# A fused multi-stage kernel on one core: its decoder stage rewritten on pairs of heads

## The chip, the core and the metric

The kernel runs on one core of a Trainium2 chip. The metric is device time in microseconds (us) of one execution, and the median of the runs is quoted. The engines are named as in the profile: PE is TensorE (PEld its weight loads), DVE VectorE, ACT ScalarE, POOL GpSimd, and SP the engine that issues the DMAs.

## The reference, cut to what matters

The kernel computes six layers one after the other. The change touches the fifth, a decoder of four layers on 8 batches of 256 tokens with 256 features, 16 heads of 64:

```python
for i in range(L):                                   # L = 4
    # _attention(_norm(x), encoder_outputs, dist, bias, ...)
    q = jnp.einsum('bfd,dnh->bfnh', x, Wq) * H ** (-0.5)
    k = jnp.einsum('btd,dnh->btnh', src, Wk)
    v = jnp.einsum('btd,dnh->btnh', src, Wv)
    logits = jnp.einsum('btnh,bfnh->bnft', k, q)
    logits = logits + bias + qs_bias[:, None]        # one 256 x 256 table per layer and batch
    w = jax.nn.softmax(logits, axis=-1)
    out = jnp.einsum('bnft,btnh->bfnh', w, v)
    y = jnp.einsum('bfnh,nhd->bfd', out, Wo)
    x = x + y
    y = jax.nn.relu(_norm(x) @ Wf1[i] + bf1[i]) @ Wf2[i] + bf2[i]
    x = x + y
```

All of it is in f32.

## The kernel before, in words

`build` calls seven stages one after the other (bias, scan, cross attention, first mixture of experts, linear attention, decoder, second mixture of experts). Between two stages every engine meets at a barrier. Each engine has its own instruction list, written out by hand, and waits on counters; nothing reorders it.

`decoder_stage` (line 1987) goes through 32 steps, one for each layer and batch, the layer in the outer place. The loop bodies of PE, ACT and DVE are unrolled over one step. In a step the 16 heads are worked through by `Heads.tensor`, `Heads.scalar` and `Heads.vector` (lines 229 to 353), at a distance of one head from stage to stage:

- PE computes the scores of head h (line 241: two matmuls, q stationary with 64 rows, k moving with 256 columns). Only the 64 rows of the array on which this head lies take part.
- DVE adds the bias table while it reads the scores out of PSUM (line 344), and takes the row maximum (line 348). ACT takes the exponential with the row sum beside it (line 302).
- PE turns the exponentials of head h-1 in four 128 x 128 transposes (line 252), ACT copies them out (line 311), and PE weighs the values for head h-2 (line 267: four matmuls, the turned probabilities stationary, v moving with 64 columns).
- DVE divides by the row sums after four heads at a time (`Heads.normalise`, lines 325 and 329). The result stands with tokens on the partitions, so PE has to turn it (line 217, 16 transposes a step) and ACT to copy it (line 290) before the output projection (line 225).

Everything else of a step stands between heads, in the dictionary `extra` of each engine (lines 2140 to 2215 for PE): the k, q and v projections of one group of four heads (lines 2077 and 2085), and for the step before (p = i - 1) the output projection, the layer norm and the feed-forward (lines 2110, 2120, 2122). A step's last heads, though, are drained inside the step: the loop over heads runs to 18, and only then does the next step's first projection begin.

DVE computes a layer norm in about 25 small instructions that wait for each other (`normalise`, lines 2293 to 2307). GpSimd does nothing in this stage. SP loads ctxT and the bias table for each step and the weights for each layer.

Of the kernel before, what the change touches and what calls it, by code (L numbers as in the profile page):

```python
# [1986 lines left out]
def decoder_stage(nc, x_in, bias_in, w, x_out):  # L1987
# [5 lines left out]
    STEPS = LAYERS * B  # L1993
    with ExitStack() as ctx:
# [17 lines left out]
        at = Heads(m, HD, HD, HD, HD ** -0.5, True)  # L2012
# [8 lines left out]

        chain = [m.counter(f"chain{n}", 17) for n in range(2)]
        added = m.counter("added", 1)
# [7 lines left out]
        step_done = m.counter("step_done", 1)  # L2031

        with nc.Block() as block:
            @block.sync
            def _(sp):
                started.open(sp)

                def load_step(i):


                    sp.wait_ge(*at.projected.at(0, i))
                    sp.dma_start(ctxT[:], w["ctxT"].rearrange("b (k p) s -> b p k s", p=P)[
                        bass.ds(i % B, 1)][0]).then_inc(ctx_loaded.sem, 16)
                    sp.wait_ge(*at.bias_added.at(0, i - 1))
                    sp.dma_start(bias[:, bass.ds(i % 2, 1)][:, 0], bias_in.rearrange("n (t p) s -> n p t s", p=P)[
                        bass.ds(i, 1)][0]).then_inc(bias_loaded.sem, 16)
# [8 lines left out]
                with sp.Fori(0, LAYERS) as l:  # L2055

                    sp.wait_ge(*at.projected.at(0, l * B))
                    load(((wk, "wk"), (wq, "wq"), (wv, "wv")), l, qkv_loaded)
                    load_step(l * B)
                    sp.wait_ge(*at.projected_out.at(0, l * B))  # L2060
# [10 lines left out]
            def _(pe):  # L2071
                def rows(weight, source):
                    def project(g, bank):
                        for mt in range(at.MT):
                            col = (g * at.MT + mt) * P
                            for k in range(DT):
                                last = pe.matmul(bank[:, mt, :], weight[:, k, col:col + P], source[:, k, :],  # L2077
                                                 start=(k == 0), stop=(k == DT - 1))
                        return last
                    return project  # L2080

                def values(g, bank):
                    for t in range(ST):
                        for k in range(DT):
                            last = pe.matmul(bank[:, t, :], ctxT[:, k, t * P:(t + 1) * P],  # L2085
                                             wv[:, k, g * at.WIDTH:(g + 1) * at.WIDTH],
                                             start=(k == 0), stop=(k == DT - 1))
                    return last

                def project(g, i):  # L2090
                    at.project(pe, g, rows(wk, ctxT), rows(wq, xnT[:, 0]), values, i)
# [8 lines left out]
                def first_projection(i):  # L2100

                    pe.wait_ge(*qkv_loaded.at(16 * 3, i // B))
                    pe.wait_ge(*ctx_loaded.at(16, i))
                    pe.wait_ge(*nT_kept[0].at(1, i))
                    project(0, i)

                def up_rows(j, i):
                    for f in range(2):
                        for k in range(DT):
                            last = pe.matmul((at.psA, at.psB)[j % 2][:, f, :],  # L2110
                                             wf1[:, k, (2 * j + f) * P:(2 * j + f + 1) * P], xnT[:, 1, k, :],
                                             start=(k == 0), stop=(k == DT - 1))
                    last.then_inc(up.sem, 1)

                def down_rows(i):
                    pe.wait_ge(*up_kept_a.at(FFT // 4, i))
                    pe.wait_ge(*up_kept_v.at(FFT // 4, i))
                    for t in range(ST):
                        for f in range(FFT):
                            pe.matmul(at.psA[:, t, :], hid[:, f, t * P:(t + 1) * P], wf2[:, f, :],  # L2120
                                      start=(f == 0), stop=False)
                        last = pe.matmul(at.psA[:, t, :], ones[:], bf2[:], start=False, stop=True)
                    last.then_inc(down.sem, 1)

                def out_0(i):
                    pe.wait_ge(*at.o_kept.at(at.GROUPS, i))
                    at.turn_out(pe, ident, 0, i)
                    at.turn_out(pe, ident, 1, i)

                def out_1(i):  # L2130
                    pe.wait_ge(*at.oT_kept.at(1, i))
                    at.turn_out(pe, ident, 2, i)
                    pe.wait_ge(*at.oT_kept.at(2, i))
                    at.turn_out(pe, ident, 3, i)

                def out_2(i):
                    pe.wait_ge(*wo_loaded.at(16, i // B))
                    at.project_out(pe, wo, i)

                def step(i, before, after):  # L2140

                    p = i - 1

                    def e0():
                        pe.wait_ge(*at.v_kept.at(1, i))
                        out_0(p)

                    def e3():
                        if before:

                            pe.wait_ge(*added.at(1, p))
                        else:
                            pe.wait_ge(*at.v_kept.at(1, i))
                        project(1, i)

                    def e5():
                        pe.wait_ge(*at.q_kept.at(2, i))
# [739 lines left out]
```

## Time and profile before

| | us |
|---|---|
| median of 3 runs | 7241.22 |
| lowest and highest run | 7237.36 and 7245.7 |
| the profiled execution: its span, the only time given for it | 7237.0 |
| decoder stage within the span (3470 to 6486) | 3016 |
| PE busy in that stage | 2867 |
| DVE, ACT, POOL busy in that stage | 1311, 1106, 0 |

A busy time is the sum over one engine's instructions. PE's ends are modelled and neighbouring matmuls overlap in it, so the length of a piece of PE work is read from the start of its first instruction to the start of the next piece's first. An f32 matmul stands in the trace as two records: a head's scores are two matmuls and read "x4".

### The profile page before, as it was taken

The page shows a single profiled execution, that of the slowest core. Times are in us where ns is not written, and L with a number is a line of the kernel's source. Part 1 is how long each engine was busy: PE and PEld are TensorE (multiplying, and loading weights), DVE is VectorE, ACT ScalarE, POOL GpSimd, SP SyncE. Part 2 cuts the span into 40 slices and gives each one's busy share as a digit, 9 for nine tenths or more (in the row PEclk, how much of TensorE's full clock was granted, in tenths as well). Part 3 has the DMA queues.
Part 4 walks back from the last instruction along what each step waited for, and adds up shares of the span by engine and source line. Part 5 has one row for each costly group of instructions (what it writes and reads, how often), then busy time and mean ns, then how long its engine had stood idle before and what let it go on. Part 6 is the DMA issues. An engine that isn't in the chain of part 4 may idle for free. (4 is left out here: it accounts for less than half of the span.)

```text
span 7237.0 us, 96472 instructions
## 1 busy us (share of the span) xinstructions
PE 6023.7 (83%) x33664; PEld 4932.7 (68%) x33664; DVE 3710.2 (51%) x7349; ACT 2258.4 (31%) x5329; POOL 491.7 (7%) x292
## 2 busy tenths in 40 slices
PE   7774655549998775688799999999999999968998
PEld 6663544437776554577577777777777777757887
DVE  8887999971222544323344444444444444445555
ACT  5552434323332000000233333333333333312221
POOL 2332232320000000000000000000000000000000
PEclk8886777775555777656799999999999999988999
DMA  0000000000001000000100010001000100010000
GB/s 23 24 26 20 6 3 3 4 6 15 12 14 34 8 7 14 11 7 3 56 6 6 6 41 6 6 6 41 6 6 6 41 6 6 6 36 30 23 23 29
DMA packets 123062, 113.59 MB, mean 16 GB/s; under 512 B 17524, under 2 KB 114853, under 8 KB 122855
## 3 DMA queue, kind: packets, MB, share of 16 engines
q1 hardware_dynamic: 122982, 112.59, 5.0%
q8 instruction: 43, 0.70, 0.0%
q14 instruction: 37, 0.30, 0.0%
HBM read 91.57 MB, written 20.97 MB: 16 GB/s over the span
## 5 line engine op out<-in xcount | busy, mean ns | idle before, releaser
L302 ACT ACTIVATE dec_prob<-dec_logit,dec_neg_max 128x256 f32<-128x256 f32 x1024 | 511.7, 500 | 1448.2 <-DVE dec_neg_max L348 1448.2
L344 DVE TENSOR_TENSOR dec_logit<-dec_psS,dec_bias 128x512 f32<-128x512 f32 x512 | 354.2, 692 | 467.5 <-PE dec_psS L241 461.6
L241 PE MATMUL dec_psS<-dec_kT,dec_qT 64*128 64x256 f32 x2048 | 579.1, 404 | 0.0
L267 PE MATMUL dec_psO<-dec_v,dec_pT 128*128 128x64 f32 x4096 | 559.8, 285 | 0.0
L267 PEld LDWEIGHTS dec_psO<-dec_v,dec_pT 128*128 128x128 f32 x4096 | 537.5, 206 | 5.7
L790 PE MATMUL ssm_psSum<-ssm_state,ssm_ident 128*128 128x256 f32 x1024 | 285.9, 448 | 211.8 <-POOL ssm_state L926 211.8
L241 PEld LDWEIGHTS dec_psS<-dec_kT,dec_qT 64*128 64x128 f32 x2048 | 343.1, 186 | 160.2 <-issue 120.3
L790 PEld LDWEIGHTS ssm_psSum<-ssm_state,ssm_ident 128*128 128x128 f32 x1024 | 233.2, 231 | 264.3 <-POOL ssm_state L926 222.8
L252 PE MATMUL dec_psT<-dec_ident,dec_prob 128*128 128x128 f32 x2048 | 342.4, 290 | 75.6 <-ACT dec_prob L302 65.8
L252 PEld LDWEIGHTS dec_psT<-dec_ident,dec_prob 128*128 128x128 f32 x2048 | 216.8, 142 | 246.9 <-ACT dec_prob L302 131.0
L464 PE MATMUL bias_psX<-bias_dT,bias_select 128*128 (+1 forms) x1024 | 281.7, 423 | 114.4 <-DMA bias_mask<-bias_mask_in 114.4
L565 DVE TENSOR_SCALAR bias_on<-bias_spread,bias_abw,bias_neg_b 128x1024 bf16<-128x1024 f32 x384 | 316.1, 878 | 87.1 <-PE bias_psP L481 46.3
L348 DVE TENSOR_REDUCE dec_neg_max<-dec_logit 128x2 f32<-128x512 f32 x512 | 351.3, 686 | 17.4
L926 POOL TENSOR_TENSOR ssm_state<-ssm_state,ssm_rowsC 128x4096 f32<-128x4096 f32 x32 | 293.1, 9159 | 740.3 <-DVE ssm_state L1007 740.3
L319 DVE COPY dec_v<-dec_psB 128x512 f32<-128x512 f32 x128 | 88.6, 692 | 488.0 <-PE dec_psB L2085 488.0
L464 PEld LDWEIGHTS bias_psX<-bias_dT,bias_select 128*128 128x128 f32 x1024 | 202.8, 209 | 142.1 <-issue 104.7
L311 ACT ACTIVATE dec_pT<-dec_psT 128x512 f32<-128x512 f32 x512 | 294.9, 576 | 12.8 <-PE dec_psT L252 12.8
L2077 PE MATMUL dec_psB<-dec_ctxT,dec_wk 128*128 128x256 f32 x1024 | 290.9, 435 | 5.5 <-DMA dec_ctxT<-ctxT_in 5.5
L1007 DVE TENSOR_TENSOR_SCAN ssm_state<-ssm_decay,ssm_state 128x4096 f32<-128x4096 f32 x32 | 286.6, 8956 | 3.3
L348 DVE TENSOR_REDUCE xat_neg_max<-xat_psS 128x2 f32<-128x512 f32 x128 | 88.1, 691 | 360.1 <-PE xat_psS L241 360.0
L241 PE MATMUL xat_psS<-xat_kT,xat_qT 32*128 32x256 f32 x512 | 245.3, 630 | 0.0
L2077 PE MATMUL dec_psA<-dec_xnT,dec_wq 128*128 128x256 f32 x1024 | 242.3, 379 | 0.0
(456 smaller groups left out, 12292.5 us busy)
## 6 DMA issues: line engine op xcount, KB each, us to landing
m_w_raw<-m_w_in SPq DMA_DIRECT2D x28, 512.0 KB, 4.1
distance_bias<-bias_bo SPq DMA_DIRECT2D x64, 128.0 KB, 1.9
dec_ctxT<-ctxT_in SPq DMA_DIRECT2D x32, 256.0 KB, 2.6
dec_bias<-distance_bias SPq DMA_DIRECT2D x32, 256.0 KB, 2.9
dec_wf<-dec_wf_in SPq DMA_DIRECT2D x8, 1024.0 KB
dec_wk<-dec_wk_in SPq DMA_DIRECT2D x4, 1024.0 KB, 4.9
dec_wq<-dec_wq_in SPq DMA_DIRECT2D x4, 1024.0 KB, 6.9
dec_wv<-dec_wv_in SPq DMA_DIRECT2D x4, 1024.0 KB, 9.0
```

The costliest lines, as they stand in the source:

```text
L241: last = pe.matmul(self.psS[h % 2][:, qt, :], self.qT[row:row + self.depth, g % 2, mt, qt * P:(qt + 1) * P], self.kT[row:row + self.depth, ...
L252: last = pe.transpose(self.psT[h % 2][:, kt, qt * P:(qt + 1) * P], self.prob[:, h % 2, qt, kt * P:(kt + 1) * P], ident[:])
L267: last = pe.matmul(self.psO[g % 2][:, qt, columns], self.pT[:, h % 2, kt, qt * P:(qt + 1) * P], self.v[:, g % 2, kt, columns], start=(kt = ...
L302: last = act.activation(self.prob[:, h % 2, qt, :], source[:, qt, :], ACT.Exp, bias=self.neg_max[:, h % 2, qt:qt + 1], accum_out=self.row_ ...
L311: act.activation(self.pT[:, (h - 1) % 2], self.psT[(h - 1) % 2][:], ACT.Copy).then_inc(self.pT_kept.sem, 1)
L344: dve.tensor_tensor(self.logit[:, h % 2], self.psS[h % 2][:], bias, ALU.add).then_inc(self.bias_added.sem, 1)
L348: dve.tensor_reduce(self.neg_max[:, h % 2, :], source[:], AX, ALU.max, negate=True).then_inc(self.max_ready.sem, 1)
L464: last = pe.matmul(psX[u % 2][:, r * S:(r + 1) * S], rows, dT[:, bass.ds(i % 2, 1), :][:, 0], start=True, stop=True)
L565: last = dve.tensor_scalar(on[u % 2][:, l, :], spread[u % 2][:], abw[:, 0, l:l + 1], neg_b[:, l:l + 1], ALU.mult, ALU.is_gt)
L790: last = pe.matmul(psSum[j % 2][:], ident[:], state[j % 2][:, n, :], start=(n == 0), stop=(n == NST - 1))
L926: pool.tensor_tensor(state[j % 2][:], state[j % 2][:], rowsC[:], ALU.mult).then_inc(read_out.sem, 1)
L2077: last = pe.matmul(bank[:, mt, :], weight[:, k, col:col + P], source[:, k, :], start=(k == 0), stop=(k == DT - 1))
```

## The change

The decoder stage no longer uses `Heads`. Its work is written out on pairs of heads, eight pairs t to a step:

- **Scores** (`scores`): the four matmuls of a pair alternate between its two heads, of which one lies on array rows 0 to 63 and the other on 64 to 127. They write two different PSUM banks.
- **Bias and maximum** (`add_bias`): one instruction each for 128 x 1024, that is, for both heads and both query tiles.
- **Scaling**: DVE inverts the row sums of the pair (`invert`), and GpSimd multiplies the exponentials by them, in place, 128 x 1024 at once. The turn then takes scaled probabilities.
- **Weighing** (`weigh`): v is stationary now, with 64 columns, and the turned probabilities move with 256 columns. The two heads of a pair write partitions 0 to 63 and 64 to 127 of one PSUM bank. The result comes out with features on the partitions, so the 16 transposes of line 217 and the 4 copies of line 290 go away, as does `Heads.normalise`; DVE copies the result into oT (`keep_o`).
- **Order**: pair t is scored in iteration t, its exponentials are taken in t+1, and it is turned and weighed in t+2, also across the border of two steps (`pair`): iterations 0 and 1 of a step turn and weigh pairs 6 and 7 of the step before. k, q and v have four buffers, one for each group; the projections, norms and feed-forward are spread over the iterations by `before_turn` and `after_turn`. A last call `step(STEPS, False, True, False)` finishes the last step.

```diff
-        at = Heads(m, HD, HD, HD, HD ** -0.5, True)
...
+                def scores(t, i, first):
+                    g, mt = t // 2, t % 2
+                    if mt == 0:
+                        pe.wait_ge(*q_kept.at(g + 1, i))
+                    if not (first and t == 0):
+                        pe.wait_ge(*biased.at(t, i))
+                    for qt in range(ST):
+                        for e in range(2):
+                            rows = slice(e * HD, (e + 1) * HD)
+                            last = pe.matmul(psS[:, e, qt, :], qT[rows, g, mt, qt * P:(qt + 1) * P], kT[rows, g, mt, :],
+                                             start=True, stop=True)
+                    last.then_inc(scored.sem, 1)
...
+                def turn(t, i, first):
+                    pe.wait_ge(*scaled.at(t + 1, i))
+                    for e in range(2):
+                        if not (first and t == 0):
+                            pe.wait_ge(*pT_kept.at(2 * t + e - 1, i))
+                        for kt in range(ST):
+                            for qt in range(ST):
+                                last = pe.transpose(psT[:, e, kt, qt * P:(qt + 1) * P],
+                                                    prob[:, t % 2, e, qt, kt * P:(kt + 1) * P], ident[:])
+                        last.then_inc(turned.sem, 1)
...
+                def weigh(t, i, first):
+                    g = t // 2
+                    pe.wait_ge(*pT_kept.at(2 * t + 2, i))
+                    if t % 2 == 0:
+                        pe.wait_ge(*v_kept.at(g + 1, i))
+                    if not (first and t < 2):
+                        pe.wait_ge(*o_kept.at(t - 1, i))
+                    for kt in range(ST):
+                        for e in range(2):
+                            col = (t % 2 * 2 + e) * HD
+                            last = pe.matmul(psO[t % 2][e * HD:(e + 1) * HD, 0:S], v[:, g, kt, col:col + HD],
+                                             pT[:, t % 2, e, kt, :], start=(kt == 0), stop=(kt == ST - 1))
+                    last.then_inc(weighed.sem, 1)
...
+                def before_turn(t, i, new, old, after):
                     p = i - 1
+                    if t < 2 and new:
+                        pe.wait_ge(*v_kept.at(t + 1, i))
+                        project_k(t + 1)
+                        pe.wait_ge(*q_kept.at(t + 1, i))
+                        project_q(t + 1)
+                    if t == 2 and old:
+                        pe.wait_ge(*(q_kept.at(3, i) if new else down_added.at(1, p - 1)))
+                        pe.wait_ge(*o_kept.at(PAIRS, p))
+                        pe.wait_ge(*wo_loaded.at(16, p // B))
+                        out_rows(0)
+                    if t == 3 and new:
+                        pe.wait_ge(*v_kept.at(3, i))
+                        project_k(3)
+                        pe.wait_ge(*(out_added.at(1, p) if old else q_kept.at(3, i)))
+                        project_q(3)
+                    if t == 4 and old:
+                        pe.wait_ge(*(v_kept.at(4, i) if new else up_kept_v.at(2, p - 1)))
+                        turn_normed(1, psB, p)
+                    if t == 5 and old:
+                        pe.wait_ge(*up_kept_a.at(1, p))
+                        up_rows(2)
+                    if t == 6 and old:
+                        pe.wait_ge(*up_kept_a.at(2, p))
+                        pe.wait_ge(*up_kept_v.at(2, p))
+                        down_rows(0)
+                    if t == 7 and after:
+                        first_rows(i + 1, old)
...
+                def after_turn(t, i, new, old, after):
+                    p = i - 1
+                    if t < 2 and new:
+                        project_v(t + 1, i)
+                    if t == 2 and old:
+                        out_rows(1)
+                    if t == 3 and new:
+                        project_v(3, i)
+                        if after:
+                            pe.wait_ge(*q_kept.at(4, i))
+                            turn_normed(0, psA, i + 1)
+                    if t == 4 and old:
                         pe.wait_ge(*ff_loaded.at(16 * 4, p // B))
+                        pe.wait_ge(*nT_kept[1].at(1, p))
+                        pe.wait_ge(*(nT_kept[0].at(1, i + 1) if after else q_kept.at(4, i) if new else out_added.at(1, p)))
+                        up_rows(0)
+                        up_rows(1)
+                    if t == 5 and old:
+                        pe.wait_ge(*up_kept_v.at(1, p))
+                        up_rows(3)
+                    if t == 6 and old:
+                        down_rows(1)
+                    if t == 7 and after:
+                        project_v(0, i + 1)
...
+                def step(i, new, old, after):
+                    first = new and not old
+                    for t in range(PAIRS):
+                        if new:
+                            scores(t, i, first)
+                        before_turn(t, i, new, old, after)
+                        if there(t - 2, new, old):
+                            turn(*pair(t - 2, i), first)
+                        after_turn(t, i, new, old, after)
+                        if there(t - 2, new, old):
+                            weigh(*pair(t - 2, i), first)
...
+            @block.gpsimd
+            def _(pool):
+                with pool.Fori(0, STEPS) as i:
+                    for t in range(PAIRS):
+                        pool.wait_ge(*inv_ready.at(t + 1, i))
+                        rows = prob[:, t % 2].rearrange("p e q k -> p (e q) k")
+                        pool.tensor_tensor(rows, rows, row_inv[:, t % 2].unsqueeze(2).to_broadcast([P, 2 * ST, S]),
+                                           ALU.mult).then_inc(scaled.sem, 1)
...
+                def keep_o(t, i):
+                    dve.wait_ge(*weighed.at(t + 1, i))
+                    if t == 0:
+                        dve.wait_ge(*out_done.at(0, i))
+                    dve.tensor_copy(oT[:, t, :], psO[t % 2][:, 0:S]).then_inc(o_kept.sem, 1)
...
+                def invert(t, i, first):
+                    dve.wait_ge(*exp_done.at(t + 1, i))
+                    if not (first and t < 2):
+                        dve.wait_ge(*scaled.at(t - 1, i))
+                    dve.reciprocal(row_inv[:, t % 2], row_sum[:, t % 2]).then_inc(inv_ready.sem, 1)
...
+                    for t in range(PAIRS):
+                        if there(t - 3, new, old):
+                            keep_o(*pair(t - 3, i))
+                        if new:
+                            add_bias(t, i, first)
+                        if there(t - 1, new, old):
+                            invert(*pair(t - 1, i), first)
+                        if t == 1 and after:
+                            dve.wait_ge(*n_turned[0].at(1, i))
+                            normalise(0, i + 1)
+                        if t in (0, 1, 3) and new:
+                            if t == 3 and old:
+                                normalise_out(p)
+                            keep_v({0: 1, 1: 2, 3: 3}[t], i)
...
```

PE, from the scores of one iteration to those of the next, in a loop step. Before, between the scores of heads 3 and 4 (psS holds scores, psT turned probabilities, psO the weighed values, psA and psB everything else):

```order
L241 MATMUL dec_psS<-dec_kT,dec_qT 128x256 x2
L246 REGISTER_ALU
L252 MATMUL dec_psT<-dec_ident,dec_prob 128x128 x4
L267 MATMUL dec_psO<-dec_v,dec_pT 128x64 x4
L2077 MATMUL dec_psB<-dec_ctxT,dec_wk 128x256 x4
L2077 MATMUL dec_psA<-dec_xnT,dec_wq 128x256 x4
L209 REGISTER_ALU
L2085 MATMUL dec_psB<-dec_wv,dec_ctxT 128x256 x4
L236 REGISTER_ALU
L241 MATMUL dec_psS<-dec_kT,dec_qT 128x256 x2
```

Now, iteration 2 of a step:

```order
L2143 MATMUL dec_psS<-dec_kT,dec_qT 128x256 x4
L2211 ISA
L2188 MATMUL dec_psA<-dec_wo,dec_oT 128x256 x8
L2148 REGISTER_ALU
L2151 ISA
L2154 MATMUL dec_psT<-dec_ident,dec_prob 128x128 x8
L2188 MATMUL dec_psA<-dec_wo,dec_oT 128x256 x8
L2160 REGISTER_ALU
L2164 REGISTER_ALU
L2168 MATMUL dec_psO<-dec_pT,dec_v 64x256 x4
L2139 REGISTER_ALU
L2143 MATMUL dec_psS<-dec_kT,dec_qT 128x256 x4
```

Scores, turn and weighing now come twice as large and half as often, the weighing has v as its stationary operand (64x256), and other matmuls stand on both sides of the turn.

DVE, from the last small instructions of the layer norm in iteration 1 to iteration 2:

```order
L2380 TENSOR_SCALAR dec_xn<-dec_x,dec_norm_mv,dec_norm_rstd 128x256 x2
L2384 REGISTER_ALU
L2385 COPY dec_norm_work<-dec_norm_rstd 128x1
L57 REGISTER_ALU
L2406 REGISTER_ALU
L2407 COPY dec_v<-dec_psB 128x512
L2413 COPY dec_oT<-dec_psO 128x256
L2418 REGISTER_ALU
L2422 TENSOR_TENSOR dec_logit<-dec_psS,dec_bias 128x1024
L2424 REGISTER_ALU
L2425 TENSOR_REDUCE dec_neg_max<-dec_logit 128x4
L2432 RECIPROCAL dec_row_inv<-dec_row_sum 128x4
```

The copy of pair 7's weighed values (line 2413), for which the output projection of iteration 2 waits, stands on DVE behind that layer norm and a copy of v.

## Rows read from the trace of the kernel before

**Rows 1.** Windows view by stage: us, then each engine's busy time (instructions), PEclk, DMA, GB/s
```profile
1613.00:2330.00 717.00, 673.80 (x2432) 537.73 (x2432) 152.44 (x420) 225.94 (x720) 0.00 (x0) 0.53 0.04 13
...
3470.00:6486.00 3016.00, 2867.18 (x15232) 2328.39 (x15232) 1311.27 (x3289) 1106.07 (x3136) 0.00 (x0) 0.96 0.05 16
```

**Rows 2.** Timeline of PE, one loop step: start us, busy us, line, out<-in
```profile
5014.21 3.67 PE L2120 MATMUL dec_psA<-dec_wf,dec_hid 128*128 128x256 f32 x16
...
5022.71 1.13 PE L241 MATMUL dec_psS<-dec_kT,dec_qT 64*128 64x256 f32 x4
...
5041.31 0.66 PE L217 MATMUL dec_psA<-dec_ident,dec_o 128*128 128x128 f32 x4
...
5048.14 7.12 PE L225 MATMUL dec_psA<-dec_wo,dec_oT 128*128 128x256 f32 x32
5055.19 1.13 PE L241 MATMUL dec_psS<-dec_kT,dec_qT 64*128 64x256 f32 x4
5056.25 0.66 PE L252 MATMUL dec_psT<-dec_ident,dec_prob 128*128 128x128 f32 x4
5056.74 1.00 PE L267 MATMUL dec_psO<-dec_v,dec_pT 128*128 128x64 f32 x8
5057.58 1.95 PE L2077 MATMUL dec_psB<-dec_ctxT,dec_wk 128*128 128x256 f32 x8
5059.37 1.89 PE L2077 MATMUL dec_psA<-dec_xnT,dec_wq 128*128 128x256 f32 x8
5061.09 1.89 PE L2085 MATMUL dec_psB<-dec_wv,dec_ctxT 128*128 128x256 f32 x8
5062.91 1.13 PE L241 MATMUL dec_psS<-dec_kT,dec_qT 64*128 64x256 f32 x4
...
5078.74 1.95 PE L2110 MATMUL dec_psA<-dec_xnT,dec_wf 128*128 128x256 f32 x8
5080.62 1.13 PE L241 MATMUL dec_psS<-dec_kT,dec_qT 64*128 64x256 f32 x4
```

**Rows 3.** The same timeline where one step ends and the next begins
```profile
5029.39 0.86 PE L252 MATMUL dec_psT<-dec_ident,dec_prob 128*128 128x128 f32 x4 [1.20 <-ACT dec_prob L302]
...
5033.35 3.52 PE L2077 MATMUL dec_psB<-dec_ctxT,dec_wk 128*128 128x256 f32 x8
...
5044.20 0.66 PE L252 MATMUL dec_psT<-dec_ident,dec_prob 128*128 128x128 f32 x4 [0.73 <-ACT dec_prob L302]
```

**Rows 4.** Windows view of the same place: PEclk is the third number from the right
```profile
5032.00:5034.00 2.00, 2.00 (x10) 1.91 (x10) 0.32 (x1) 0.00 (x0) 0.00 (x0) 0.50 0.00 0
```

**Rows 5.** Timeline of DVE: the first and the 31st addition of the attention output
```profile
3597.65 0.69 DVE L2312 TENSOR_TENSOR dec_x<-dec_x,dec_psA 128x512 f32 x1 [7.19 <-PE dec_psA L225]
...
6338.56 0.69 DVE L2312 TENSOR_TENSOR dec_x<-dec_x,dec_psA 128x512 f32<-128x512 f32 x1 [6.98 <-PE dec_psA L225]
```

**Rows 6.** Timeline of DVE: first and last instruction of one layer norm, and a copy of v
```profile
5011.52 0.74 DVE L121 BATCH_NORM_STATS2 dec_norm_stats<-dec_x 128x6 f32 x2
...
5016.26 0.15 DVE L2306 COPY dec_norm_work<-dec_norm_rstd 128x1 f32<-128x1 f32 x1
...
5063.02 0.69 DVE L319 COPY dec_v<-dec_psB 128x512 f32<-128x512 f32 x1 [0.43 <-PE dec_psB L2085]
```

**Rows 7.** Timeline of DVE and POOL in the scan stage, one GpSimd product and its neighbours
```profile
842.05 1.64 DVE L971 TENSOR_SCALAR ssm_conv<-ssm_psP,ssm_dtp_b 128x256 f32<-128x256 f32 x4
843.72 8.38 DVE L974 SCALAR_TENSOR_TENSOR ssm_soft<-ssm_conv 128x1024 f32<-128x1024 f32 x1
...
858.05 1.23 DVE L981 TENSOR_TENSOR ssm_sig_c<-ssm_sig_c,ssm_soft 128x1024 f32<-128x1024 f32 x1 [5.01 <-ACT ssm_sig_c L863]
...
842.22 8.80 POOL L926 TENSOR_TENSOR ssm_state<-ssm_state,ssm_rowsC 128x4096 f32<-128x4096 f32 x1 [15.49 <-DVE ssm_state L1007]
```

**Rows 8.** Line 527, GpSimd in the bias stage: durations in ns, min/median/max
```profile
L527 POOL TENSOR_TENSOR bias_t<-bias_sums,bias_dn x128: 504/958/1093, 46.1 to 552.8; 128x128 f32 x128
```

More of the change, by code:

```diff
@@ L2030, in decoder_stage, with pair, there @@
         down = m.counter("down", 1, ahead=1)
-        step_done = m.counter("step_done", 1)
+        down_added = m.counter("down_added", 1)
+        def pair(t, i):
+            return (t, i) if t >= 0 else (t + PAIRS, i - 1)
+        def there(t, new, old):
+            return new if t >= 0 else old
         with nc.Block() as block:
@@ L2071, in _ @@
             def _(pe):
[L2072 to L2080, printed above, removed]
@@ L2082, in values, with project_rows, project_k @@
-                def values(g, bank):
+                def project_rows(bank, weight, source, g, done):
+                    for mt in range(MT):
+                        col = (g * MT + mt) * P
+                        for k in range(DT):
+                            last = pe.matmul(bank[:, mt, :], weight[:, k, col:col + P], source[:, k, :],
+                                             start=(k == 0), stop=(k == DT - 1))
+                    last.then_inc(done.sem, 1)
+                def project_k(g):
+                    project_rows(psB, wk, ctxT, g, k_done)
@@ L2113, in up_rows @@
                     last.then_inc(up.sem, 1)
[L2115 to L2123, printed above, removed]
@@ new lines, in keep_turned, with step @@
+                def keep_turned(t, i, first):
+                    for e in range(2):
+                        act.wait_ge(*turned.at(2 * t + e + 1, i))
+                        if e == 0 and not (first and t < 2):
+                            act.wait_ge(*weighed.at(t - 1, i))
+                        act.activation(pT[:, t % 2, e], psT[:, e], ACT.Copy).then_inc(pT_kept.sem, 1)
+                def step(i, new, old, after):
+                    first = new and not old
+                    p = i - 1
+                    for t in range(PAIRS):
+                        if there(t - 1, new, old):
+                            exps(*pair(t - 1, i), first)
+                        if t in (0, 1, 3) and new:
+                            keep_qk({0: 1, 1: 2, 3: 3}[t], i)
+                        if t == 4 and old:
+                            keep_normed(1, psB, p)
+                        if t == 5 and old:
+                            keep_up(2, p)
+                        if t == 7 and after:
+                            keep_qk(0, i + 1)
+                        if there(t - 2, new, old):
+                            keep_turned(*pair(t - 2, i), first)
+                        if t == 3 and after:
+                            keep_normed(0, psA, i + 1)
+                        if t == 4 and old:
+                            keep_up(0, p)
```

332 lines of the change are left out of this document (148 added, 184 removed).

## The prediction

> **What bounds the kernel now.** First the windows by stage: the decoder stage takes 3016 us of the span, and PE is busy for 2867 us of them at a mean granted clock of 0.96, with DVE at 1311, ACT at 1106 and POOL at 0 [rows 1]. So this stage ends when PE has done its work, and the question is how much work that is and how much PE waits. Second, PE's timeline in one loop step gives a price for every piece, read from start to start [rows 2]: scores of a head 1.06 us (5055.19 to 5056.25), turn 0.49, weighing 0.84, k, q and v of a group 1.79, 1.72 and 1.82, output projection 7.05 (5048.14 to 5055.19), one quarter of the first feed-forward matrix 1.88, the whole second one 8.50 (5014.21 to 5022.71), and four transposes of line 217 as much as a turn. Over a step: 16 x (1.06 + 0.49 + 0.84) + 4 x 5.33 + 7.05 + 4 x 1.88 + 8.50 + 6 x 0.49 (four turns of the output, two of normed rows) = 85.6 us. Third, the distance of steps: the additions of the attention output of steps 0 and 30 start at 3597.65 and 6338.56 [rows 5], so a step takes 91.36 us, 5.8 more than its work. Fourth, where these go: at a step's end PE waits 1.20 us and 0.73 us for exponentials, and the k projection between those takes 3.52 us where 1.95 is usual [rows 2, 3]; there the granted clock is 0.50, the 1.2 GHz level [rows 4]. Before it fell PE had waited and turned and weighed the last heads with nothing else in between.
>
> **The change part by part, per step.** *Turns of the output (line 217):* four blocks at 0.49 go, -2.0 us. ACT's copies and DVE's divisions with them stand off PE and are worth nothing by themselves.
>
> *Scores:* 16 blocks of 1.06 us, four records each, become 8 blocks of eight records on alternating halves of the array. No row shows two halves at work at once, so I bound it. One after the other, four more records of 0.215 us (a q projection is eight records in 1.72) make 1.92 us. Fully side by side, a pair costs what a head costs: 1.06. An f32 matmul is two records on the same half, so in program order the halves come as 0, 0, 1, 1, 0, 0, 1, 1; if a record can lie only beside its neighbour of the other half, eight records take five times, 1.06 + 0.215 = 1.28 us (an estimate from these rows). I take 1.28, nearer the lower end, as the program puts the halves next to each other on different banks and partitions. It saves 16 x 1.06 - 8 x 1.28 = 6.7 us.
>
> *Weighing:* 16 x 0.84 become 8 blocks of eight records with 256 moving columns on the two halves of the output. The nearest row is the score block, the same records and the same change of array shape on both sides: 1.92, 1.28 or 1.06. With 1.28 it saves 3.2 us; one after the other it would lose 1.9.
>
> The two ends of that price can also be had from the Trainium skill: "TensorEngine Tiling (Array Packing)", Tiling Modes, says that different tiles can execute weight loads and matmuls in parallel, which would make both blocks 1.06 and the result 6664 us. "TensorE: Matmul & The Clock Gate", Part 3, adds that matmuls start and end in program order, which speaks for five times. No run here shows either yet.
>
> So PE's work is 53.2 us of unchanged pieces (16 turns, four groups, output, feed-forward, two turns of normed rows) + 16 x 1.28 = 73.7 us.
>
> *DVE:* a 128 x 1024 instruction takes 1.23 us [rows 7]; adding the bias and the maximum make 2.5 us a pair, 20 us a step, as now 16 x 1.4. DVE and ACT stay near the 41 and 35 us a step that they have now (1311 / 32, 1106 / 32) and below PE: nothing.
>
> *GpSimd:* 8 products of 128 x 1024 are new. One of 128 x 4096 takes 8.80 us [rows 7] and one of 128 x 128 takes 0.50 to 1.09 [rows 8]. By size from the first, 2.2 us; eight times the usual 0.96 of the second, 7.7 us; a line through 8.80 and 0.50 gives 2.4, which I take, since the large instruction is the nearer in kind. That is 19 us a step, hidden: a pair is turned a whole iteration (7 to 11 us) after it is inverted.
>
> *What GpSimd holds up:* while the 8.80 us product ran, a DVE instruction whose operands are all in SBUF took 8.38 us, in place of 1.23, until the product's end, and four that read PSUM ran on in 1.64 [rows 7]. A layer norm (4.9 us from its first instruction to its last [rows 6]) is made of such instructions, and in iterations 1 and 3 it stands right behind `invert`, which starts a product. About 1.1 us of it run free, the other 3.8 begin when the product ends. From the end of the scores: bias and maximum 2.5, release and reciprocal 0.3, product 2.5, rest of the norm 3.8, copy of v 0.7, copy of pair 7's result 0.4, release 0.15: 10.35 us. PE has from there k, q, turn, v, weighing and the next scores, 8.9 us, so the output projection starts 1.5 us late. In iteration 3 it is 9.95 against 9.4, so 0.6 us. New waits: 2.1 us a step.
>
> *Order:* the drain at the step's end goes. Every turn has at least one projection, feed-forward or output block in front of it, and every weighing one of 1.8 us or more behind its turn, which covers ACT's copies. So I set the 5.8 us of waits and half clock to the 2.1 us above. SP's loads keep their places: ctxT is reloaded after the last v of a step, four iterations ahead of use.
>
> *Sum:* 32 steps x (85.6 - 73.7 = 11.9) + 30 loop steps x (5.8 - 2.1 = 3.7) = 380 + 111 = 491 us. Span 7237.0 - 491 = 6746; the median of the runs lies 4.2 above the span: **6750 us**.
>
> **The rivals.**
> *The halves do work side by side:* 1.06 for both blocks, work 70.2 us, waits 3.0, since PE is sooner at the place where DVE is late. 32 x 15.4 + 30 x 2.8 = 577: 6664 us. For it: the bound is a row, a head alone. Against: two records of one half follow each other.
>
> *The halves do not overlap (the change doesn't do what it says):* 1.92 for both, work 83.9, waits 0.2. 32 x 1.6 + 30 x 5.6 = 220: 7021 us. For it: nothing in this trace shows overlap. What is left is the transposes and the drain.
>
> *The clock keeps falling once a step,* now at the late output projection: of the 5.8 us, 3.9 are not waits [rows 3], 30 x 3.9 = 116 on top of the forecast: 6866 us. I count it within the forecast.
>
> *GpSimd is slow:* 7.7 us a product adds 5.3 us at both norms, 30 x 10.6: 7068 us. For it: half of the small products took 0.96 or more. Against: the large ones.
>
> *Slower: the clock stays at the 1.2 GHz level.* In the cross-attention stage PE is busy for 673.8 of 717 us and granted 0.53 [rows 1]: an attention on fewer array rows and columns than this one. If half-array scores and weighing bring the decoder there, its work becomes 147 us a step, and the kernel takes about 9040 us. It decides once more than (91.4 - 75.8) / 73.7, about a fifth of a step's work, runs at half the clock. Against: this stage already has scores on 64 rows and holds 0.96, and between the blocks stand full-array matmuls.
>
> **How the numbers follow.** Forecast (five times, with or without the clock's fall) 0.52; side by side 0.14; no overlap 0.22; GpSimd slow 0.06; clock 0.06. All but the last are faster by far more than 0.2% (14 us, about what a measurement of this kernel can tell from no change). The range reaches from a little below 6664, since the new waits may be less, to a little above 7021: 6640 to 7040. It leaves out the last two cases and some of the edges. Faster 0.93, within 0.2% 0.01, slower 0.06.
>
> **What would show it.** In the profile after: decoder stage near 2525 us; steps 75.8 us apart; score and weighing blocks of eight records near 1.28 us from start to start (1.06 and 1.92 are the rivals); GpSimd's product near 2.4 us; a DVE instruction of the norm in iterations 1 and 3 that lasts to the product's end, and PE waiting 1.5 us before the output projection; granted clock above 0.96 with no k projection at 3.5 us. I am wrong if PE waits before every turn or weighing (the pipeline is too short), or if the clock in the stage falls to 0.5.

## The result and the profile after

Median 6571.86 us after (6568.87 to 6579.48, four runs) against 7239.29 before (four runs on the same chip): ratio 0.908, interval 0.905 to 0.910. The change saves 667 us where 491 were forecast, and the time lies 68 us below the range. Executions of one kernel fall on levels some 40 us apart, which goes with the clock granted ahead of the decoder stage (0.63 from 2900 to 3470 us in the profile of after, 0.58 in that of the product on DVE, a run of 6640.00), so the experiments are read by the step of the decoder stage, where every version of after is granted 1.00 from 3600 to 5600 us.

The windows view of after, the decoder stage and 2000 us out of its middle, columns as in [rows 1]:

```profile
3470.00:5820.00 2350.00, 2218.25 (x12672) 1710.40 (x12672) 1280.04 (x2885) 1002.77 (x3008) 484.59 (x256) 0.98 0.06 20
3600.00:5600.00 2000.00, 1955.36 (x11206) 1508.11 (x11204) 1100.81 (x2422) 884.74 (x2660) 427.80 (x226) 1.00 0.05 17
```

By these rounded edges the stage is 666 us shorter, and PE is still the engine that fills it. One loop step of after in the timeline of PE (start, busy us, line, out<-in), as in [rows 2]:

```profile
4504.15 1.14 PE L2143 MATMUL dec_psS<-dec_kT,dec_qT 64*128 64x256 f32 x8
4505.22 1.99 PE L2115 MATMUL dec_psB<-dec_ctxT,dec_wk 128*128 128x256 f32 x8
4507.05 1.89 PE L2115 MATMUL dec_psA<-dec_xnT,dec_wq 128*128 128x256 f32 x8
4508.78 1.04 PE L2154 MATMUL dec_psT<-dec_ident,dec_prob 128*128 128x128 f32 x8
4509.65 1.89 PE L2130 MATMUL dec_psB<-dec_wv,dec_ctxT 128*128 128x256 f32 x8
4511.38 0.60 PE L2176 MATMUL dec_psA<-dec_ident,dec_xn 128*128 128x128 f32 x4
4511.91 1.08 PE L2168 MATMUL dec_psO<-dec_pT,dec_v 128*64 128x256 f32 x8
4512.92 1.14 PE L2143 MATMUL dec_psS<-dec_kT,dec_qT 64*128 64x256 f32 x8
4514.35 0.66 PE L2176 MATMUL dec_psB<-dec_ident,dec_xn 128*128 128x128 f32 x4 [0.30 <-DVE dec_v L2407]
...
4528.05 3.72 PE L2195 MATMUL dec_psA<-dec_wf,dec_hid 128*128 128x256 f32 x16
4531.70 0.69 PE L2196 MATMUL dec_psA<-dec_bf,dec_ones 1*128 1x256 f32 x2
4532.33 1.09 PE L2154 MATMUL dec_psT<-dec_ident,dec_prob 128*128 128x128 f32 x8
4533.26 3.62 PE L2195 MATMUL dec_psA<-dec_wf,dec_hid 128*128 128x256 f32 x16
...
4556.17 1.99 PE L2115 MATMUL dec_psB<-dec_ctxT,dec_wk 128*128 128x256 f32 x8
...
4563.44 1.13 PE L2143 MATMUL dec_psS<-dec_kT,dec_qT 64*128 64x256 f32 x8
4565.87 3.72 PE L2188 MATMUL dec_psA<-dec_wo,dec_oT 128*128 128x256 f32 x16 [1.29 <-DVE dec_oT L2413]
...
4574.86 1.13 PE L2143 MATMUL dec_psS<-dec_kT,dec_qT 64*128 64x256 f32 x8
```

From the first scores to the last it is 70.71 us, one step (91.36 before [rows 5]). Eight score records take 1.07 us from start to start, what four took before [rows 2]; eight weigh records 1.01. The two brackets are the only waits: 1.6 us a step. The k projection takes 1.83 us; the one of 3.52 at half the clock [rows 3, 4] is gone.

The additions of the attention output of steps 0 and 29 in the timeline of DVE of after:

```profile
3584.30 0.69 DVE L2391 TENSOR_TENSOR dec_x<-dec_x,dec_psA 128x512 f32 x1 [6.09 <-PE dec_psA L2188]
...
5634.69 0.69 DVE L2391 TENSOR_TENSOR dec_x<-dec_x,dec_psA 128x512 f32 x1 [6.07 <-PE dec_psA L2188]
```

29 steps of 70.70 us. Of the 659 us between the two spans (7237.0 and 6577.7), 30 x 20.66 = 620 lie in the loop and the other 39 at its ends.

What GpSimd does to DVE, in the timeline of DVE and then of POOL of after, iteration 1:

```profile
4558.69 0.17 DVE L2432 RECIPROCAL dec_row_inv<-dec_row_sum 128x4 f32<-128x4 f32 x1
4558.77 0.72 DVE L121 BATCH_NORM_STATS2 dec_norm_stats<-dec_x 128x6 f32 x2
4559.60 0.25 DVE L128 BATCH_NORM_AGGREGATE dec_norm_mv<-dec_norm_stats 128x2 f32<-128x6 f32 x2
4559.88 0.97 DVE L133 COPY dec_norm_var<-dec_norm_mv 128x2 f32<-128x2 f32 x1
4560.88 0.17 DVE L134 TENSOR_SCALAR dec_norm_half<-dec_norm_var 128x2 f32<-128x2 f32 x1
...
4564.29 0.15 DVE L2385 COPY dec_norm_work<-dec_norm_rstd 128x1 f32<-128x1 f32 x1
4564.56 0.69 DVE L2407 COPY dec_v<-dec_psB 128x512 f32<-128x512 f32 x1
4565.17 0.41 DVE L2413 COPY dec_oT<-dec_psO 128x256 f32<-128x256 f32 x1
...
4558.93 1.89 POOL L2364 TENSOR_TENSOR dec_prob<-dec_prob,dec_row_inv 128x1024 f32<-128x1024 f32 x1 [6.18 <-DVE dec_row_inv L2432]
```

A copy of two elements per partition takes 0.97 us and ends at 4560.85, 0.03 after the product (4558.93 + 1.89): the hold-up of [rows 7] in small. Behind it stand the rest of the norm, the copy of v and pair 7's copy into oT, which ends at 4565.58; the output projection starts at 4565.87.

### The profile page after: what moved, and what is told of

The parts are those of the page before. It is cut to its first block and busy times, and to the rows that moved or that the text cites. A ratio compares the mean times of both kernels' runs of the same rounds, so it can differ in the third digit from the quotient of the medians.

```text
span 6577.7 us, 90289 instructions
## 1 busy us (share of the span) xinstructions
PE 5379.1 (82%) x31104; PEld 4318.2 (66%) x31104; DVE 3683.2 (56%) x6965; ACT 2154.1 (33%) x5201; POOL 976.3 (15%) x548
## 5 line engine op out<-in xcount | busy, mean ns | idle before, releaser
L2364 POOL TENSOR_TENSOR dec_prob<-dec_prob,dec_row_inv 128x1024 f32<-128x1024 f32 x256 | 484.6, 1893 | 3668.6 <-DVE dec_row_inv L2432 3668.6
L2422 DVE TENSOR_TENSOR dec_logit<-dec_psS,dec_bias 128x1024 f32<-128x1024 f32 x256 | 312.8, 1222 | 131.0 <-PE dec_psS L2143 131.0
L2425 DVE TENSOR_REDUCE dec_neg_max<-dec_logit 128x4 f32<-128x1024 f32 x256 | 312.3, 1220 | 8.8
L2143 PE MATMUL dec_psS<-dec_kT,dec_qT 64*128 64x256 f32 x2048 | 290.4, 402 | 0.8 <-DVE dec_logit L2422 0.8
L2168 PE MATMUL dec_psO<-dec_pT,dec_v 128*64 128x256 f32 x2048 | 277.6, 392 | 5.2 <-ACT dec_pT L2327 5.2
L2154 PE MATMUL dec_psT<-dec_ident,dec_prob 128*128 128x128 f32 x2048 | 267.5, 274 | 2.5 <-POOL dec_prob L2364 2.5
L2188 PE MATMUL dec_psA<-dec_wo,dec_oT 128*128 128x256 f32 x1024 | 234.5, 382 | 39.4 <-DVE dec_oT L2413 38.9
L2115 PE MATMUL dec_psB<-dec_ctxT,dec_wk 128*128 128x256 f32 x1024 | 257.0, 394 | 5.6 <-DMA dec_ctxT<-ctxT_in 5.6
L2143 PEld LDWEIGHTS dec_psS<-dec_kT,dec_qT 64*128 64x128 f32 x2048 | 176.4, 186 | 110.5 <-issue 97.9
L2299 ACT ACTIVATE dec_kT<-dec_psB 128x512 f32<-128x512 f32 x128 | 76.4, 597 | 521.8 <-PE dec_psB L2115 521.8
```

The lines of the kernel that those rows point to most:

```text
L2143: last = pe.matmul(psS[:, e, qt, :], qT[rows, g, mt, qt * P:(qt + 1) * P], kT[rows, g, mt, :], start=True, stop=True)
L2154: last = pe.transpose(psT[:, e, kt, qt * P:(qt + 1) * P], prob[:, t % 2, e, qt, kt * P:(kt + 1) * P], ident[:])
L2168: last = pe.matmul(psO[t % 2][e * HD:(e + 1) * HD, 0:S], v[:, g, kt, col:col + HD], pT[:, t % 2, e, kt, :], start=(kt == 0), stop=(kt == S ...
L2364: pool.tensor_tensor(rows, rows, row_inv[:, t % 2].unsqueeze(2).to_broadcast([P, 2 * ST, S]), ALU.mult).then_inc(scaled.sem, 1)
L2422: dve.tensor_tensor(logit[:, t % 2].rearrange("p e q k -> p e (q k)"), psS[:].rearrange("p e q k -> p e (q k)"), here, ALU.add).then_inc(b ...
L2425: dve.tensor_reduce(neg_max[:, t % 2, :], logit[:, t % 2].rearrange("p e q k -> p (e q) k"), AX, ALU.max, negate=True).then_inc(max_ready. ...
```

## The experiments

The theory after the result: records on the two halves run side by side, and PE's work is all that is left but for 1.6 us a step of waits behind the norms. Open were whether their order in the list matters, what the overlap is worth, and what GpSimd and the drain cost. Ratios are to the kernel before, in the same series of runs; the step is the distance of two attention additions on DVE.

| kernel | median us (runs) | ratio, 95% interval | step us |
|---|---|---|---|
| after | 6571.86 (4) | 0.908, 0.905 to 0.910 | 70.70 |
| scores half by half | 6572.94 (4) | 0.909, 0.904 to 0.913 | 70.76 |
| weighing half by half | 6575.62 (4) | 0.909, 0.905 to 0.914 | 70.74 |
| norms ahead | 6521.82 (6) | 0.900, 0.897 to 0.903 | 68.97 |
| drain in each step | 6608.99 (4) | 0.913, 0.908 to 0.918 | 71.25 |
| product on DVE | 6603.09 (6) | 0.910, 0.907 to 0.914 | 71.67 |
| scores on one half | 6774.56 (4) | 0.931, 0.923 to 0.939 | 76.33 |
| weighing on one half | 6768.46 (5) | 0.933, 0.929 to 0.937 | 76.76 |
| both on one half | 6959.47 (4) | 0.961, 0.956 to 0.966 | 82.74 |
| norms ahead, bias on DVE | 6485.98 (6) | 0.892, 0.889 to 0.896 | 67.58 |

**Order of the halves.** The loops in `scores`, and in `weigh`, the other way round:

```diff
-                    for qt in range(ST):
-                        for e in range(2):
+                    for e in range(2):
+                        for qt in range(ST):
```

> The four score matmuls of a pair are issued half by half (both query tiles of one head, then both of the other) in place of alternately. In the changed kernel eight score records take 1.07 us from start to start, as four did before. Theory (records run side by side only where the program puts the two halves next to each other): only the two records at the border overlap, so seven times of 0.21 us in place of four, a block of 1.70 us, 8 x 0.63 = 5.0 us more a step, less about 1.0 us of the present waits for DVE that the longer iterations swallow: about 6700 us. Rival 1 (each half runs through its own records whatever the order): block 1.07 us, 6572 us. Rival 2 (no overlap at all is left): block 1.92 us, about 6770 us.

> The same for the weighing: both key tiles of one head, then both of the other. The block now takes 1.01 us. Theory (neighbours in program order only): 1.01 + 3 x 0.21 = 1.64 us, again 5.0 us a step less 1.0 us of waits: about 6700 us. Rival 1 (order does not matter): 6572 us. Rival 2 (no overlap left): block 1.85 us, about 6770 us.

No difference, either time. Scores half by half, then weighing half by half, PE:

```profile
4513.21 1.14 PE L2143 MATMUL dec_psS<-dec_kT,dec_qT 64*128 64x256 f32 x8
4514.28 1.99 PE L2182 MATMUL dec_psA<-dec_xnT,dec_wf 128*128 128x256 f32 x8
```

```profile
4504.90 1.09 PE L2168 MATMUL dec_psO<-dec_pT,dec_v 128*64 128x256 f32 x8
4505.92 1.13 PE L2143 MATMUL dec_psS<-dec_kT,dec_qT 64*128 64x256 f32 x8
```

Four records of one half ahead of four of the other take as long as alternating ones (1.07 us for the scores, 1.02 for the weighing). The timeline of the kernel with scores half by half, narrowed to a hundredth of a microsecond (4505.90 to 4505.91), has two records at work at once:

```profile
4505.74 0.49 PE L2143 MATMUL dec_psS<-dec_kT,dec_qT 64*128 64x256 f32 x2
```

The eight records of this block start two by two, 0.01 us apart, as they do in the alternating one, though four of one half stand first in the list. So it isn't only with its neighbour that a record overlaps, which is the picture that the "five times" came from.

**Everything on one half.** Scores: `rows = slice(0, HD)` for both heads, so that the second head's scores are left out and the first's made twice. Weighing: `psO[t % 2][0:HD, e * S:(e + 1) * S]`, head after head, with two copies into oT.

> The scores of both heads are taken with the K and Q rows of the first head, so that all eight records of a block stand on the same half of the array (the second head of each pair is left out and the first made twice); the number of records, columns and writes is the same. Theory (the eight records take four times because records on different halves run side by side): the block goes from 1.06 to 2.12 us, 8 x 1.06 = 8.5 us per step, of which the waits of 1.6 us per step can hide a part: step 77.6 to 79.2, 6790 to 6845 us. Rival (64-row records come at that rate whatever half they stand on, since the next stationary is loaded beside them): block stays 1.06, about 6572 us.

> The weighing of both heads goes to the first 64 columns of the array, to two pieces of the same bank, one head after the other, and VectorE copies the two pieces out with two instructions in place of one (nothing is left out). Theory (side by side on the two column halves): the block goes from 1.01 to about 2.05 us, 8 x 1.04 = 8.3 us per step, less up to 1.6 of waits: 6780 to 6840 us. Rival (the rate does not depend on the half): 6572 to 6590 us.

> Both of the above: the pipeline across pairs and steps stays, and nothing lies side by side on the array's halves (second heads' scores left out, the first made twice). Theory: 16.8 us per step over the change, less up to 1.6 of waits, so a step of 85.9 to 87.5 and 7060 to 7110 us; against 7239 before that leaves 130 to 180 us for the pipeline and the weighing with v stationary alone. Rival (the two blocks' overlap is worth nothing): 6572 us.

PE of the kernel with both on one half, one iteration, and then of the one with scores on one half, narrowed to 4505.30 to 4505.31:

```profile
4504.51 1.94 PE L2168 MATMUL dec_psO<-dec_pT,dec_v 128*64 128x256 f32 x8
4506.38 1.99 PE L2143 MATMUL dec_psS<-dec_kT,dec_qT 64*128 64x256 f32 x8
4508.30 1.99 PE L2115 MATMUL dec_psB<-dec_ctxT,dec_wk 128*128 128x256 f32 x8
...
4505.22 0.48 PE L2143 MATMUL dec_psS<-dec_kT,dec_qT 64*128 64x256 f32 x1
```

The same records take 1.87 and 1.92 us in place of 1.01 and 1.07, and start one by one, at least 0.21 us apart. The theory holds and its rival falls: the halves run side by side. All three kernels came out faster than expected, because I doubled the block; 1.92, the prediction's price for no overlap, is the measured one. By the step: 8 x (1.92 - 1.07 + 1.87 - 1.01) = 13.7 us, less the 1.6 of waits that this work hides, is 12.1; measured 82.74 - 70.70 = 12.04.

So the 20.66 us a step come apart: 12.04 from overlap, with the waits that it brings out already taken off, and 8.62 from the rest, which is there without any (91.36 - 82.74).

**The norms ahead of what starts a product.** In DVE's list, iterations 1 and 3:

```diff
+                        if t == 3 and old:
+                            normalise_out(p)
                         if there(t - 3, new, old):
                             keep_o(*pair(t - 3, i))
+                        if t == 1 and after:
+                            dve.wait_ge(*n_turned[0].at(1, i))
+                            normalise(0, i + 1)
                         if new:
                             add_bias(t, i, first)
                         if there(t - 1, new, old):
                             invert(*pair(t - 1, i), first)
-                        if t == 1 and after:
-                            dve.wait_ge(*n_turned[0].at(1, i))
-                            normalise(0, i + 1)
                         if t in (0, 1, 3) and new:
-                            if t == 3 and old:
-                                normalise_out(p)
                             keep_v({0: 1, 1: 2, 3: 3}[t], i)
-                        elif t == 3 and old:
-                            normalise_out(p)
```

> DVE does the two layer norms of a step ahead of the bias addition and of the inversion of iterations 1 and 3, so that no GpSimd product is in flight while they run; everything else as in the change. Theory (the norms lose time to GpSimd's product and so make PE wait 1.29 us before the output projection and 0.36 us before the turn of the normed rows): the small copy of the norm's variance falls from 0.95 us on average to 0.17, both waits go, 31 x 1.65 = 51 us less: about 6521 us. Rival (DVE is late because its list is long, not because it is held up): the waits stay or move to the turns, 6560 to 6590 us.

PE of this kernel, at the output projection, and then DVE, the copy in a norm:

```profile
4536.41 1.14 PE L2143 MATMUL dec_psS<-dec_kT,dec_qT 64*128 64x256 f32 x8
4537.48 3.72 PE L2188 MATMUL dec_psA<-dec_wo,dec_oT 128*128 128x256 f32 x16
...
4529.67 0.17 DVE L133 COPY dec_norm_var<-dec_norm_mv 128x2 f32<-128x2 f32 x1
```

The waits are gone (1.07 us from scores to output projection, no bracket), the copy is back at 0.17, and the step is 1.73 us shorter. (A bracket counts from the modelled end of the block before it; from start to start the two waits cost 1.36 and 0.36.) The rival falls. PE is busy for all of the 2000 us from 3600 to 5600:

```profile
3600.00:5600.00 2000.00, 2000.00 (x11484) 1545.23 (x11483) 1087.00 (x2495) 912.13 (x2726) 439.59 (x232) 1.00 0.05 17
```

**The product on DVE.** `invert` is followed on DVE by the multiplication, and GpSimd's list is empty.

> The product of P with the inverse row sums (256 times, 1.89 us on GpSimd after the change) is made on VectorE, right behind the reciprocal, and GpSimd has nothing to do in the decoder stage. Theory (GpSimd's part only cleared VectorE, TensorE stays the bound): VectorE was busy 1101 us of the 2000 between 3600 and 5600 us and gets 8 x about 1.2 us per step more, less what GpSimd held up (two 128x2 copies of the norms from .95 back to .17, additions from 1.22 to about 1.1); it stays under 80 per cent, and the step stays within 1.5 us of 70.7, so 6540 to 6620 us. Rival (the product on VectorE stands in the chain from scores to weighing, TensorE waits for it at every pair): 8 x 1.2 = 9.6 us per step more, about 6880 us.

PE of this kernel at the same two places, and DVE at the product:

```profile
4538.31 3.71 PE L2188 MATMUL dec_psA<-dec_wo,dec_oT 128*128 128x256 f32 x16 [1.78 <-DVE dec_oT L2404]
...
4557.98 0.66 PE L2176 MATMUL dec_psB<-dec_ident,dec_xn 128*128 128x128 f32 x4 [0.78 <-DVE dec_v L2398]
...
4530.84 1.22 DVE L2426 TENSOR_TENSOR dec_prob<-dec_prob,dec_row_inv 128x1024 f32<-128x1024 f32 x1
4531.98 0.75 DVE L121 BATCH_NORM_STATS2 dec_norm_stats<-dec_x 128x6 f32 x2
```

The product delays the norm by its whole 1.22 us, where GpSimd's held its third instruction up by 0.80 (0.97 against 0.17). Both waits grow by 0.5, the step by 0.97, as the theory had it: GpSimd's part of the change is worth some 31 us, and that only through the two norms, since the other six products a step make PE wait for nothing in either kernel.

**The drain in each step.** The last two pairs are turned and weighed inside their step (loops over t to `PAIRS + 2`, to `PAIRS + 3` on DVE for `keep_o`).

> The last two pairs of a step are turned and weighed inside the step, ahead of the next step's first scores, as before the change; pairs, halves and GpSimd's product stay. Theory (carrying pairs across the border of two steps is worth what PE waits there): pair 6 waits about 0.9 us for its copies, pair 7 about 1.3 us for GpSimd's product and 0.9 us for its copies, 3.1 us a step, 31 x 3.1 = 96: about 6670 us, and up to 6770 us if the granted clock falls to the 1.2 GHz level at each drain as it did before. Rival (the pipeline across steps is worth nothing, all comes from the halves): 6572 us.

PE of this kernel at the drain:

```profile
4506.52 1.09 PE L2154 MATMUL dec_psT<-dec_ident,dec_prob 128*128 128x128 f32 x8
4508.35 1.08 PE L2168 MATMUL dec_psO<-dec_pT,dec_v 128*64 128x256 f32 x8 [0.74 <-ACT dec_pT L2327]
4509.36 1.09 PE L2154 MATMUL dec_psT<-dec_ident,dec_prob 128*128 128x128 f32 x8
4511.19 1.08 PE L2168 MATMUL dec_psO<-dec_pT,dec_v 128*64 128x256 f32 x8 [0.74 <-ACT dec_pT L2327]
```

The expectation was too high: two waits of 0.74 come, and the 1.29 before the output projection goes, because pair 7's result is now kept before the norm. The step is 0.55 us longer, 18 us over the stage; the medians, 37 apart, are not what decides here. From start to start the account closes: each of the two turns stands for 1.83 us up to its weighing, in place of 0.87, which is 1.91 more, and the 1.36 before the output projection go. Nor does the clock fall here: it is granted 1.00 from 3600 to 5600 us. The 1.20 us wait and the half clock of before [rows 3, 4] thus don't come with a drain as such.

**Something taken off PE.** On top of the norms ahead, the bias of the down projection (two one-row products per step, L2196) goes to DVE as an addition to x.

> The version with the norms ahead, and beside that the bias of the down projection leaves TensorE: its two one-row products per step go, the bias lies on all partitions, and VectorE adds it to x in iteration 5 ahead of the third kept up block. Theory (with the norms ahead TensorE never waits, so whatever leaves it comes off the time in full): from the start of one bias product to the next block 0.63 us, twice per step, 32 steps: 40 us under 6522, so 6482 (6475 to 6490), with no wait on the down projection; VectorE gets one addition of 128x512 (0.69 us for the others) per step. Rival (the addition delays the kept up block on VectorE and the down projection waits for it): up to 0.7 us of the 1.26 per step is given back, about 6505; if the bias products lie hidden beside the blocks after them, nothing changes, 6522.

PE of this kernel has no wait at the down projection, and DVE pays 0.66 us (the bias products and their neighbours in after stand above, at 4528.05 to 4533.26):

```profile
4550.48 3.72 PE L2196 MATMUL dec_psA<-dec_wf,dec_hid 128*128 128x256 f32 x16
4554.04 1.04 PE L2155 MATMUL dec_psT<-dec_ident,dec_prob 128*128 128x128 f32 x8
4554.91 3.62 PE L2196 MATMUL dec_psA<-dec_wf,dec_hid 128*128 128x256 f32 x16
...
4411.32 0.66 DVE L2397 TENSOR_TENSOR dec_x<-dec_x,dec_bf 128x512 f32 x1
```

The step falls by 1.39 us (1.25 expected) to 67.58, and the time to 6485.98, 86 us under the change. The 0.14 over the products' own time lie in their neighbours: the first half of the down projection takes 3.56 us in place of 3.65, the turn behind the first product 0.87 in place of 0.93. It is the fastest version, and its ratio's interval ends just under that of the norms ahead.

## Why the prediction was wrong where it was

**The step that failed is the price of the blocks**, "eight records take five times, 1.06 + 0.215 = 1.28 us". Eight records take four times. With the scores at 8.7 and the weighing at 8.1 us a step, 16.8 stand where 20.5 were put: 3.7 of the 5.1 us by which the step is shorter than forecast (75.8). The argument was that a record lies only beside its neighbour of the other half. Both orders of the halves run at the same rate, so the argument falls with the number. Its two ends were right: 1.06 and 1.92 are the measured 1.07 and 1.92. The rival "side by side" was the case, and I gave it 0.14. The rule of "TensorEngine Tiling (Array Packing)", Tiling Modes, in the Trainium skill (different tiles work in parallel) agrees with 1.07 against 1.92. The one of the Trainium skill's "TensorE: Matmul & The Clock Gate", Part 3 (matmuls start and end in program order), doesn't fit the kernel with scores half by half: two records start there 0.01 us apart while four of one half stand first in the list, and on one half no two start within 0.21.

**Smaller terms, the same way.** A turn of eight transposes takes 0.88 us, not 2 x 0.49: 0.8 us a step. A transpose takes 0.11 us to the next start, but the first one behind the 64-row scores (before) takes 0.165; in after seven of eight turns stand behind blocks of 128 rows and have no such first, and the one behind a one-row bias product has. Waits are 1.6, not 2.1: 0.5. The rest of the step (projections, output, feed-forward, normed rows) is 45.3 against 45.4. Together 3.7 + 0.8 + 0.5 + 0.1 = 5.1, the whole difference.

**The side-by-side rival's own number** (6664) was 92 us high: it put the waits at 3.0 because PE would be sooner where DVE is late, and kept 0.98 for a turn. Its work of 70.2 came out as 69.1, so its step of 73.2 is 2.5 too long, some 77 of the 92 us.

**Right:** PE as the bound before and after. The wait before the output projection, forecast 1.5, is 1.29; the one before the turn of normed rows, 0.6, is 0.30; both stand where they were put and go when the norms move ahead. That the first came so near is in part luck, since both terms of its difference were about 0.6 us too long: from the end of the scores to the output projection DVE's chain takes 9.70 us (4556.17 to 4565.87) and not 10.35, with a product of 1.89 and not 2.4, and PE's blocks take 8.34 (to 4563.44 + 1.07) and not 8.9. One reading of [rows 7] was off as well: the instruction held up there ended 1.08 us after the product (852.10 against 851.02), not with it. The clock's fall at the step's end is gone, as the sum had it, and the half-array blocks don't bring the stage to the 1.2 GHz level: 1.00 from 3600 to 5600.

**The half clock of before was priced too high**, at 3.9 us in every step. The steps of before are not all alike: of the first 30, 7 take 88.9 us and the other 23 about 92.1, and 91.36 is their mean. In the short ones the same wait comes at the step's end, but the k projection behind it takes its usual time:

```profile
3841.42 0.66 PE L252 MATMUL dec_psT<-dec_ident,dec_prob 128*128 128x128 f32 x4 [1.21 <-ACT dec_prob L302]
...
3843.74 1.95 PE L2077 MATMUL dec_psB<-dec_ctxT,dec_wk 128*128 128x256 f32 x8
```

So the fall costs 3.2 us where it comes, 2.5 on average, and the wait and the drain don't set it off by themselves. Of the 5.8 us that the prediction put down to waits and half clock, 1.9 are waits, 2.5 the clock, and 1.4 pieces of PE work that take longer in place than their price; since all of them go, the forecast lost nothing by it, but the rival in which the clock keeps falling would have cost about 75 us and not 116. Nor is the reason given for that saving, that the drain goes, the whole of it: with the drain put back 0.55 us return, not 5.8.

**The 8.62 us without overlap** can be checked by the prediction's rows. Turns of the output 2.0; the 5.8 above the pieces' prices, all gone in the kernel with both on one half, which has no wait; scores 16 x 1.06 - 8 x 1.92 = 1.6; turns 0.8; and the weighing loses 8 x 1.87 - 16 x 0.84 = 1.5. Sum 8.7. With v stationary and no overlap the weighing itself would have been 1.5 us a step slower than before; the turns of the output that this form does away with are worth 2.0, so without the halves that part of the change would little more than pay for itself.

What stays open: how far ahead in the list a record of the other half may stand, beyond the four tried here; what exactly set off the half clock of before; and which part of the rewriting, if not the order across steps, took it and the waits at the step's end away.

## What to carry to other kernels

Where a matmul needs only half of the array, the other half is worth filling: the scores of two heads on separate halves here cost what one's cost, in either order, and without overlap the same records cost 1.8 times as much. Once the bounding engine no longer waited, what was taken off it counted in full here (1.39 us a step for products of 1.25), and the cheap place for it was the engine with slack; but look at what that engine holds up: a GpSimd product on SBUF stretched a 0.17 us DVE instruction to 0.97, and moving a chain of small instructions ahead of the one that starts the product took that out of the path. To price an overlap that no row shows, give the two ends real chances rather than argue to a value between them.

## What the runs showed of the hardware that was not expected

- The overlap of the halves does not need alternating records: runs of four and four overlap as fully (1.07 and 1.02 us) as pairs do.
- It holds for both kinds of split, 64 of the array's rows (scores: 1.92 to 1.07) and 64 of its columns (weighing: 1.87 to 1.01).
- The price of a block depends on its neighbours by a few hundredths: eight transposes in one block take 0.88 us, two blocks of four 0.98, and taking two one-row products of 0.63 us out of a step saved 1.39, not 1.25. The traces show where: the first transpose takes 0.165 us behind 64-row scores or a one-row product and 0.11 behind a full projection, and the half of the down projection between scores and a one-row product takes 3.65 and not 3.56. That the change in the number of rows is the reason is likely, but no run varies it alone.
- Of 30 steps of before with the same work and the same 1.20 us wait at the end, the granted clock fell in 23 and not in 7.
